# Weighted expert sum split over two engines: VectorE multiplies, GpSimd adds

## The edit

For each expert VectorE now issues one instruction over all four tiles, which multiplies the PSUM bank by the weights (broadcast over the 128 features) into one of two SBUF buffers, `scaled`, and signals the bank free (`y_used`, `down_used`). GpSimd waits for that signal, adds the buffer to X, and signals the addition (`y_added`, `down_added`), on which VectorE waits before it fills the same buffer again, and on which the bias add, the next layer and the store of the output wait. The merge weights and the numbers of warming matmuls are changed too: one less in each FFN front, and one more in attn0, two in linear, two in moe and one in heads.

```diff
-    FFN_W = [3.5, 3.82, 3] + [1.38] * 4 + [0.3, 1.38, 2.46, 0.39, 1.49, 1.48, 2.49] + [1.38] * 6 + [1.79, 2.18, 2.08]
+    FFN_W = [3.5, 3.82, 3] + [1.38] * 4 + [0.3, 1.38, 2.46, 0.39, 1.49, 1.48, 2.49, 1.38, 1.38, 0.68] + [1.38] * 3 + [1.79, 2.18, 2.78]
-    MOE_W = [3.96, 3.1, 3.78, 4.13, 3.24, 2.99] + [1.3] * 13 + [2.08] * 5 + [1.3] * 10
-    LINEAR_W = [3.5, 3.82, 2.76, 0.59, 1.84, 1.7, 2.17]
+    MOE_W = [3.96, 3.1, 3.78, 4.13, 3.24, 2.99] + [1.3] * 13 + [2.08] * 5 + [1.3] * 3 + [0.54, 2.06, 1.3, 1.04, 1.56, 1.3, 1.3]
+    LINEAR_W = [1.52, 5.8, 2.76, 0.59, 1.84, 1.7, 2.17]
-    PRE_W = [1.76, 3.72, 2.25, 1.88, 0.52, 0.52, 1.84, 0.75, 0.75]
+    PRE_W = [1.76, 3.72, 2.25, 1.88, 0.52, 0.52, 1.84, 0.51, 0.84]
-    WARM = dict(ffn=(1, 3, 0), attn0=(0, 2, 0), linear=(0, 2, 0), moe=(1, 0, 0), pre=(0, 0, 0), out=(0,), heads=(3, 3))
+    WARM = dict(ffn=(0, 3, 0), attn0=(0, 2, 1), linear=(2, 2, 0), moe=(1, 0, 2), pre=(0, 0, 0), out=(0,), heads=(3, 4))
...
-        hT = area(0, 2)
+        hT, scaled = area(0, 2), area(9, 2)
...
 # TensorE, ffn and moe
-                            pe.wait_ge(y_used[s].sem, y_used[s].at(n, (d - 1) * T))
+                            pe.wait_ge(y_used[s].sem, y_used[s].at(n, d - 1))
...
-                            pe.wait_ge(down_used[s].sem, down_used[s].at(n, (e - 1) * T))
+                            pe.wait_ge(down_used[s].sem, down_used[s].at(n, e - 1))
...
 # GpSimd, ffn
-                yield from idle(FFN - FRONT)
+                yield from idle(4)
+                for e in range(NE0):
+                    wait(y_used[s], n, e + 1)
+                    if e:
+                        wait(y_added[s], n, e)
+                    elif batch is not None and not batch.is_zeroth():
+
+                        pool.wait_ge(x_free[s].sem, batch.times(16))
+                        pool.nop(nofuse=True)
+                    base = X[s] if e or batch is None else Xin[s]
+                    G.tensor_tensor(X[s][:, :, :], scaled[s][:, e % 2, :].rearrange("p (t d) -> p t d", t=T),
+                                    base[:, :, :], ALU.add).then_inc(y_added[s].sem, 1)
+                    yield
+                    if e < NE0 - 1:
+                        yield
+                yield
...
 # GpSimd, moe
+                def add_expert(e):
+
+                    wait(down_used[s], n, e + 1)
+                    if e:
+                        wait(down_added[s], n, e)
+                    G.tensor_tensor(X[s][:, :, :], scaled[s][:, e % 2, :].rearrange("p (t d) -> p t d", t=T),
+                                    X[s][:, :, :], ALU.add).then_inc(down_added[s].sem, 1)
+
+                for u in range(NU + 2):
+                    yield
+                    if u < NU:
+                        wait(h1_saved[s], n, u + 1)
+                        wait(up_ready[s], n, u + 1)
+                        if u >= GR:
+                            wait(down_done[s], n, u - GR + 1)
+                        G.tensor_tensor(gT[s][:, u % GR, :], upT[s][:, u % 2, :], h1T[s][:, u % 2, :], ALU.mult)\
+                            .then_inc(g_ready[s].sem, 1)
+                    if u >= 3 and (u - 3) % CH == CH - 1:
+                        add_expert((u - 3) // CH)
+                    if u == NU + 1:
+                        add_expert(NE1 - 1)
+                    yield
...
 # VectorE, ffn
                 for e in range(NE0):
                     dve.wait_ge(y_ready[s].sem, y_ready[s].at(n, e + 1))
-                    base = src if e == 0 else X[s][:, :, :]
-                    for t in range(T):
-                        if e:
-                            dve.wait_ge(y_used[s].sem, y_used[s].at(n, (e - 1) * T + t + 1))
-                        V_.scalar_tensor_tensor(out=X[s][:, t, :],
-                                                in0=bank[:, (Y1, Y0)[e % 2][s], t * P:(t + 1) * P],
-                                                scalar=wroute[s][:, t, e:e + 1], in1=base[:, t, :],
-                                                op0=ALU.mult, op1=ALU.add).then_inc(y_used[s].sem, 1)
+                    if e >= 2:
+                        dve.wait_ge(y_added[s].sem, y_added[s].at(n, e - 1))
+                    V_.tensor_tensor(tiles(scaled[s][:, e % 2, :]), tiles(bank[:, (Y1, Y0)[e % 2][s], :]),
+                                     wroute[s][:, :, e:e + 1].to_broadcast([P, T, P]), ALU.mult)\
+                        .then_inc(y_used[s].sem, 1)
...
                 dve.wait_ge(y_ready[s].sem, y_ready[s].at(n, NE0 + 1))
-                dve.wait_ge(y_used[s].sem, y_used[s].at(n, NE0 * T))
+                dve.wait_ge(y_added[s].sem, y_added[s].at(n, NE0))
...
 # VectorE, moe
                     dve.wait_ge(down_done[s].sem, down_done[s].at(n, u + 1))
-                    for t in range(T):
-                        if e:
-                            dve.wait_ge(down_used[s].sem, down_used[s].at(n, (e - 1) * T + t + 1))
-                        V_.scalar_tensor_tensor(out=X[s][:, t, :],
-                                                in0=bank[:, (Y1, Y0)[e % 2][s], t * P:(t + 1) * P],
-                                                scalar=wroute[s][:, t, e:e + 1], in1=X[s][:, t, :],
-                                                op0=ALU.mult, op1=ALU.add).then_inc(down_used[s].sem, 1)
+                    if e >= 2:
+                        dve.wait_ge(down_added[s].sem, down_added[s].at(n, e - 1))
+                    V_.tensor_tensor(tiles(scaled[s][:, e % 2, :]), tiles(bank[:, (Y1, Y0)[e % 2][s], :]),
+                                     wroute[s][:, :, e:e + 1].to_broadcast([P, T, P]), ALU.mult)\
+                        .then_inc(down_used[s].sem, 1)
```

More of the change, by code:

```diff
@@ L10 @@
 AX_X = mybir.AxisListType.X
-DVE_OWN, POOL_OWN = 188, 48
+DVE_OWN, POOL_OWN = 184, 48
 P = 128
@@ L331, in macaron_kernel @@
         y_ready = rises("y_ready", NE0 + 1)
-        y_used = rises("y_used", NE0 * T)
+        y_used = rises("y_used", NE0)
+        y_added = rises("y_added", NE0)
         mgate_ready = rises("mgate_ready")
@@ L344, in macaron_kernel @@
         down_done = rises("down_done", NU)
-        down_used = rises("down_used", NE1 * T)
+        down_used = rises("down_used", NE1)
+        down_added = rises("down_added", NE1)
         qkv_ready = rises("qkv_ready", 3)
@@ L495, in moe @@
                 if load is not None:
-                    sp.wait_ge(y_used[s].sem, y_used[s].at(n, T))
+                    sp.wait_ge(y_added[s].sem, y_added[s].at(n, 1))
                     sp.dma_start(Xin[s][:, :, :], x_v[load.times(2, s)]).then_inc(x_loaded[s].sem, 16)
@@ L500, in moe @@
                 if batch is not None:
-                    sp.wait_ge(down_used[s].sem, down_used[s].at(n, NE1 * T))
+                    sp.wait_ge(down_added[s].sem, down_added[s].at(n, NE1))
                     sp.dma_start(out_v[batch.times(2, s)], X[s][:, :, :]).then_inc(x_free[s].sem, 16)
@@ L1044, in moe @@
                 yield
-                for u in range(NU):
-                    yield
[L1047 to L1052, removed]
+                def add_expert(e):
[5 more added lines that the diff above has]
+                for u in range(NU + 2):
+                    yield
+                    if u < NU:
[9 more added lines that the diff above has]
+                        add_expert(NE1 - 1)
                     yield
-                yield from idle(4)
             def pre(n, f, s):
@@ L1191, in ffn @@
                 dve.wait_ge(route_ready[s].sem, route_ready[s].at(n, 1))
-                if batch is not None and not batch.is_zeroth():
-                    dve.wait_ge(x_free[s].sem, batch.times(16))
                 yield
@@ L1264, in moe @@
                 yield from front(f, s, Y[s], False, True)
-                own(V_.scalar_tensor_tensor(out=X[s][:, :, :], in0=Y[s][:, :, :], scalar=0.5, in1=X[s][:, :, :],
-                                            op0=ALU.mult, op1=ALU.add))
+                V_.scalar_tensor_tensor(out=X[s][:, :, :], in0=Y[s][:, :, :], scalar=0.5, in1=X[s][:, :, :],
+                                        op0=ALU.mult, op1=ALU.add)
                 dve.wait_ge(mgate_ready[s].sem, mgate_ready[s].at(n, 1))
@@ L1314, in moe @@
                         add_expert(NU - 1)
-                        dve.wait_ge(down_used[s].sem, down_used[s].at(n, NE1 * T))
+                        dve.wait_ge(down_added[s].sem, down_added[s].at(n, NE1))
                     yield
```

## What the kernel has to compute

```python
# layer-0 FFN, 8 experts, weights w are zero but for the two largest scores
h = relu(einsum('nd,edh->neh', xf, W1) + b1)
y = einsum('neh,ehd->ned', h, W2) + b2
out = einsum('ned,ne->nd', y, w)            # x = x + 0.5 * out
# layer-1 mixture, 4 experts, weights comb are zero but for the two largest probabilities
for e in range(4):
    h = silu(xf @ w1[e]) * (xf @ w3[e])
    out = out + comb[:, e:e + 1] * (h @ w2[e])   # x = x + 0.5 * (... + out)
```

## The kernel as it stood

| what | value |
|---|---|
| median of three executions | 3848.12 us (3835.88 to 3848.33) |
| profiled execution, its own time | 3829.99 us |
| profiled execution, span | 3828.3 us |
| mean granted TensorE clock | 0.969 |
| TensorE matmuls busy | 3382.8 us, 88% of the span |
| VectorE busy | 2631.0 us, 69% |
| ScalarE busy | 1676.1 us, 44% |
| GpSimd busy | 1253.4 us, 33% |

### Profiler output for the unedited kernel

One profiled execution on the slowest core, in us unless ns is written; L12 is line 12 of the kernel. 1 busy time (PEld: TensorE's weight loads), 2 busy tenths in 40 slices (PEclk: granted clock), 3 DMA queues, 4 the chain that ended last, 5 costly groups with the idle time before them and its releaser, 6 DMA issues.

```text
span 3828.3 us, 73316 instructions
## 1 busy us (share of the span) xinstructions
PE 3382.8 (88%) x21685; PEld 2007.1 (52%) x21956; DVE 2631.0 (69%) x7331; ACT 1676.1 (44%) x3059; POOL 1253.4 (33%) x2324
## 2 busy tenths in 40 slices
PE   6889999899998998989989899998999989998887
PEld 4454555455554555545555455554555545555454
DVE  5685767757677576675777767777667676777664
ACT  2435344354443543435435444344443444443534
POOL 3224332343223432234323342233422334232333
PEclk8899999999999999999999999999999999999999
DMA  2110000100101001010010100101001010010000
GB/s 58 20 26 12 20 17 8 36 2 20 24 2 36 2 20 24 2 37 2 20 24 2 37 2 21 24 6 32 5 18 23 17 21 16 6 20 17 18 20 4
DMA packets 56729, 68.74 MB, mean 18 GB/s; under 512 B 7497, under 2 KB 52817, under 8 KB 54673
## 3 DMA queue, kind: packets, MB, share of 16 engines
q1 hardware_dynamic: 54384, 62.11, 8.0%
q10 hardware_dynamic: 1920, 1.57, 0.1%
HBM read 9.13 MB, written 4.19 MB: 3 GB/s over the span
## 4 chain that ended last, share of the span: by engine, by line
PE 61%; DVE 23%; issue 7%; ACT 4%; POOL 3%; ACTq 1%; DVEq 0%; DMA 0%; POOLq 0%; SPq 0%; another core or an unknown queue 0%
PE bank L725 7%; PE bank L719 7%; PE bank L821 7%; DVE nmax L1363 6%; PE bank L737 6%; PE bank L605 5%; PE bank L615 5%; PE bank L807 5%; PE bank L767 4%; PE bank L563 2%; PE bank L769 2%; DVE XN L1142 2%; DVE work L1304 1%; DVE XR L1142 1%; DVE stats L1118 1%
## 5 line engine op out<-in xcount | busy, mean ns | idle before, releaser
L1363 DVE TENSOR_REDUCE nmax<-bank 128x1 f32<-128x512 f32 (+3 forms) x1408 | 848.3, 637 | 285.6 <-PE bank L769 265.6
L974 ACT ACTIVATE work<-bank 128x512 f32<-128x512 f32 x1280 | 731.5, 598 | 523.9 <-PE bank L807 392.2
L1086 POOL TENSOR_SCALAR_AFFINE_SELECT work<-work 128x256 f32<-128x256 f32 (+1 forms) x1280 | 471.4, 371 | 1094.1 <-ACT work L974 1084.9
L1051 POOL TENSOR_TENSOR work<-work 128x512 f32<-128x512 f32 x384 | 494.8, 1291 | 771.0 <-DVE work L1304 635.2
L767 PE MATMUL bank<-Ks,Qs 128*128 128x128 bf16 (+3 forms) x1954 | 503.5, 304 | 77.4 <-DVE nmax L1363 62.3
L807 PE MATMUL bank<-Qs,Ks 128*128 128x128 bf16 (+3 forms) x1936 | 434.2, 302 | 55.1 <-DVE nmax L1363 41.1
L1304 DVE SCALAR_TENSOR_TENSOR work<-work,bank 128x512 f32<-128x512 f32 x384 | 262.9, 685 | 303.4 <-PE bank L725 272.3
L737 PEld LDWEIGHTS bank<-w,work 128*128 128x128 f32 x3072 | 391.9, 193 | 131.2 <-issue 102.5
L719 PE MATMUL bank<-xT,w 128*128 128x512 f32 x768 | 420.0, 629 | 29.7 <-ACT work L933 27.9
L725 PE MATMUL bank<-xT,w 128*128 128x512 f32 x768 | 408.6, 614 | 42.4 <-DVE work L1304 42.2
L930 ACT ACTIVATE work<-bank 128x512 f32<-128x512 f32 x384 | 227.9, 593 | 486.2 <-PE bank L719 486.2
(11 more groups left out here) (153 smaller groups left out, 4225.7 us busy)
## 6 DMA issues: line engine op xcount, KB each, us to landing
Qs<-Qs SPq DMA_DIRECT2D x64, 288.0 KB
Qs<-q_part SPq DMA_DIRECT2D x96, 128.0 KB
Ks<-k_part SPq DMA_DIRECT2D x288, 32.0 KB
Qs<-Qs SPq DMA_DIRECT2D x64, 96.0 KB
Xin<-in_x SPq DMA_DIRECT2D x16, 256.0 KB, 4.7
out_x<-X SPq DMA_DIRECT2D x16, 256.0 KB, 2.3
w<-in_w SPq DMA_DIRECT2D x3, 768.0 KB, 6.2
Qs<-nmaxT ACTq DMA_DIRECT2D x128, 12.0 KB
```

Of the source, the lines that this page charges most:

```text
L974: A(E[s][:, m % RING, :], bank[:, ring_bank(("t", (g, u)), s), :], ACT.Exp, scale=float(HD) ** -0.5).then_inc(e_ready[s].sem, 1)
L1051: G.tensor_tensor(gT[s][:, u % GR, :], upT[s][:, u % 2, :], h1T[s][:, u % 2, :], ALU.mult)\
L1086: G.affine_select(out=v, in_=v, compare_op=ALU.is_ge, fill=0.0, base=0, pattern=pat, channel_multiplier=-1).then_inc(e_masked[s].sem, 1)
L1363: V_.tensor_reduce(nmax[s][:, g % 2, heads[0]:heads[0] + c, t], src, AX_X, ALU.max, negate=True).then_inc(mx_used[s].sem, 1)
```

## On the chip

The edit cost 2.0% of the run time.

The changed kernel takes 3917.41 us (3914.75 to 3920.12) against 3845.99 us in the same comparison: a ratio of 1.0197, with a 95% interval of 1.0177 to 1.0217. (Ratios are estimated over all executions, and lie about 0.001 or less from the quotient of the two medians, here 1.0186.) It is 71 us slower, where 3808 us were forecast, and it lies outside the range. The mean granted TensorE clock is 0.969 in both profiled executions, so the clock is not what changed.

What follows compares the result with a forecast made beforehand. The last-ending chain ran 61% through TensorE and 23% through VectorE, whose time counts only where TensorE waits for it. 3848 - 38 - 6 + 14 - 10 = about 3808 us, range 3755 to 3865.

Steps and rivals of the forecast that it cites:

- VectorE gives up four multiply-adds of 1.12 us an expert for one multiply of 0.69 us, 165 us in all: Over 256 + 128 experts, one 512-element operation reading PSUM replaces four multiply-adds, saving VectorE 0.43 us each, 165 us.
- GpSimd has room for 384 adds, mostly off the chain: GpSimd takes 384 adds at 1.29 us, 495 us more, on an engine busy 13.92 to 24.10 of 50 us.
- 23% of the chain times 165 us, so 38 us off the end, and another 6 from TensorE's own waits: VectorE's 23% chain share takes about 38 us off; TensorE's 11.6 us of waits for FFN accumulations shrink by 6.
- the stretch of 1650 to 1700 us: Here TensorE really waits for VectorE: VectorE is busy 38.86 us of 50 and TensorE falls to 37.29.
- The closing add of a stage comes 0.86 us later; 14 us: At each of 64 expert stages the closing add comes 0.86 us later; a quarter is charged, 14 us lost.
- The new merge weights, 10 us: They put VectorE's and GpSimd's work where TensorE asks for it, an estimated 10 us gained.
- The strongest way to the other side: GpSimd's order holds up the masks and products, 3910 us: GpSimd's 384 adds, waiting for VectorE, each delay TensorE 0.3 us: 115 us against 54 gained, about 3910; slower had 0.17.

## Looking back

### Why the forecast of 3808 us was wrong

**The main cause.** The change lost 71 us (3917.41 against 3845.99 us) mainly because GpSimd's 384 adds, 1.27 us each, make VectorE stand still: VectorE's instructions with two SBUF operands, and its normalizing tensor_scalar ones (XR and XN, which scale the input of a layer), don't go on until GpSimd's instruction has ended. VectorE's stalls (each instruction's time above the tenth percentile of its own kind and shape, summed) rose from 134.5 to 200.8 us. Of these 66 us, 41.5 lie in the XR instructions, and TensorE's matmuls waited 54.2 us for these, where they had waited 29.9; the rest lies mostly at the routing and at a layer's statistics, and how that reaches TensorE was not followed. The kernel before, with 384 adds of spare buffers put on GpSimd for which nobody waits, took 3919.78 us, a ratio of 1.0215 and 80 us over the kernel before beside it, with stalls of 212.6 us; with each add replaced by six short fills that keep GpSimd as long, it took 3862.29 us, 1.0049 and 20 us over, with 137.4 us. So some 60 us come from the long instructions alone, with which the stalls come and go. By the Trainium skill (SBUF — State Buffer, Who interferes with whom), VectorE's instruction with two SBUF inputs contends with a GpSimd instruction that reads SBUF and not with one that only writes, and one in a two-port mode, which tensor_scalar can take, contends with GpSimd without that condition; the one that comes second blocks fully. The traces agree: behind a 1.27 us add all of 8, 9 and 15 two-operand instructions of three kinds stalled, by 1029, 866 and 612 ns, and behind a fill of the same length none did, while all of 30 tensor_scalar ones stalled behind either; those that read PSUM stalled behind neither.

Point by point:

- *VectorE gives up four multiply-adds of 1.12 us an expert for one multiply of 0.69 us, 165 us in all.* The prices were right (256 multiplies took 175.5 us, 0.69 us each). VectorE's busy time fell by only 89 us, since 66 us of stalls came in.
- *GpSimd has room for 384 adds, mostly off the chain.* This step failed, and with it the forecast: the sum had no cost for the adds, and 384 of them that nobody waits for cost 80 us, some 60 of them by holding up VectorE. GpSimd's busy share (33% before, 44% after) did leave room. But a busy share doesn't tell whom an engine's instructions hold up. The kernel before already showed it: at one place (1487.73 us) four XR instructions took 2.15 us beside GpSimd's gate products, and four XN ones of the same shape 1.10 us after them.
- *23% of the chain times 165 us, so 38 us off the end, and another 6 from TensorE's own waits.* Mis-sized: with the change's adds cut to 4 elements (most of the sum left out, all waits kept) the stalls were those of before (134.3 us), VectorE was busy 156 us less than before, and the kernel took 1.0023 of the time. With 14 us of delay at the start in it, the relief was worth some 7 us, an estimate; the rest turned into waiting. The groups of VectorE's row maxima and gate halves, of the kernel before and then of that one with short adds, show it in their idle time:
```profile
L1363 DVE TENSOR_REDUCE nmax<-bank 128x1 f32<-128x512 f32 (+3 forms) x1408 | 848.3, 637 | 285.6 <-PE bank L769 265.6
...
L1304 DVE SCALAR_TENSOR_TENSOR work<-work,bank 128x512 f32<-128x512 f32 x384 | 262.9, 685 | 303.4 <-PE bank L725 272.3
```
```profile
L1388 DVE TENSOR_REDUCE nmax<-bank 128x1 f32<-128x512 f32 (+3 forms) x1408 | 851.4, 638 | 332.9 <-PE bank L771 313.8 <-POOL nparts L1106 2.0 <-DVE X L1240 0.4
...
L1329 DVE SCALAR_TENSOR_TENSOR work<-work,bank 128x512 f32<-128x512 f32 x384 | 262.9, 685 | 345.4 <-PE bank L727 328.5 <-ACT work L932 10.1 <-DVE XN L1175 4.0
```
  VectorE waits for TensorE 48 and 56 us longer in these two groups. An engine's share of the chain is no price for each us taken from it: what counts is whether the very instructions that shrink are waited for, and TensorE had waited for the FFN's only 12 us. In the stretch of 1650 to 1700 us, taken as one where VectorE counts, the weighted adds of the mixture were 2.08 us of VectorE's 38.86, those of the FFN none, and the row maxima 21.68, in the kernel before (line 1281, then line 1363; busy us of VectorE, instructions):
```profile
1650.00:1700.00 50.00, 2.08 (x8) 0.90 0.21 41
```
```profile
1650.00:1700.00 50.00, 21.68 (x36) 0.90 0.21 41
```
- *The closing add of a stage comes 0.86 us later; 14 us.* Right in kind: the next layer's statistics waited 16.5 us for the mixture's multiply-adds before and 50.6 us for its adds after. But this isn't what made the loss: the kernel before with 384 such spare adds on GpSimd has no such handover, and is as slow (1.0215).
- *The new merge weights, 10 us.* Right in sign and too small: with the old weights and warming matmuls the split took 3931.7 us, 14 us more (20 by the ratios, 1.0251 and 1.0197). On the old operations the new ones cost 16 us (3856.28 against 3839.8 us).
- *The strongest way to the other side: GpSimd's order holds up the masks and products, 3910 us.* The time came out close to it, but by luck, for it went another way: the kernel before with 384 spare adds of 4 elements on GpSimd, behind the same waits, took 1.0015 (0.9999 to 1.0030) of the time, so such holds cost next to nothing.
- Not foreseen: at the start the first FFN's adds stand behind GpSimd's setup of constants, which runs until 40.2 us; the second layer's inverse root came 15.7 us later. No run moved the setup; this part is read from the two traces.

The pieces: 16 us at the start, and 56 us spread over the span, where some 60 us that go with the stalls stand against a few us of relief. How the few us divide between relief, closing adds, the new merge and GpSimd's own time was not taken apart further.

### What to carry to other kernels

Before work is moved to GpSimd, list VectorE's instructions that run in the same stretch and have two SBUF operands or are tensor_scalar from SBUF to SBUF: each can be held up for the rest of a GpSimd instruction (the two-operand ones by an add, not by a fill). In this kernel 384 long GpSimd instructions cost more by that, some 60 us, than by their time, at most 20. Price a saving by who waits for the very instructions that shrink, and not by their engine's share of the chain. And look at what already stands in the target engine's order, at the start too.

### What was not expected of the hardware

- The stall is complete: in the counted cases every two-operand VectorE instruction that began within a GpSimd add waited it out, a 4-element one for 1029 ns on average, and instructions that read PSUM lost about 20 ns at most.
- A GpSimd fill that reads nothing still stalls tensor_scalar (30 of 30, by 677 ns on average), so a change of the operation alone freed nothing in the sum (225.4 us of stalls against 212.6); cutting it into short instructions did (137.4 us).
